# Issuing the four transfers that spread a chunk's h from ScalarE instead of SyncE, in a two-layer cross-interaction kernel on eight cores

## The chip, the cores and the metric

The kernel runs on the 8 cores of one Trainium2 chip. Every core runs the same program on its own eighth of the batch, and no data passes between cores. The metric is the device time in microseconds (us) of the slowest core. The kernel before takes 294.13 us, the median of 2 runs (293.98 and 294.28).

## The reference, cut to what matters

The input holds 1024 samples of 32 fields, each a vector of 64. Two layers follow. Each forms all products of its input rows with the 32 fields, element by element along the 64, contracts them with a weight matrix, adds a bias and takes Relu:

```
x0 = inputs                      # [1024, 32, 64]
h  = inputs                      # 32 rows in layer 0, 64 rows in layer 1
for i in (0, 1):
    z   = einsum('bhd,bmd->bhmd', h, x0).reshape(batch, H * M, 64)
    out = relu(einsum('bcd,oc->bod', z, W[i]) + b[i])          # 128 rows
    if i == 0: h = out[:, :64];  finals.append(out[:, 64:])
    else:      finals.append(out)
return sum(concatenate(finals, axis=1), axis=-1)               # [1024, 192]
```

All of it is in float32. The first 64 rows of layer 0's output are the `h` of layer 1; the other 64, and all 128 of layer 1, are summed over the 64 elements and are the result.

## The kernel before, in words

**Tiling.** A core has 128 samples of 64 elements, 8192 columns, cut into 16 chunks of 512. For each chunk, layer 0 contracts one group of products, the item `(0, c, 0)`, and layer 1 four groups, the items `(1, c, 0)` to `(1, c, 3)`. `ORDER` (L33) fixes the order of the items for all engines: the four of chunk `c`, then layer 0 of chunk `c + 3`. `z`, `zh` and `zl` are rings of four slots (`RING`), one slot an item.

**Who does what.** SyncE (SP) issues the loads. VectorE (DVE) makes the products `z`. ScalarE (ACT) rounds part of them to the shorter float32r format (`high`, L293 and L296, tile `zh`); GpSimd (POOL) subtracts to get the rest (L429, tile `zl`). TensorE (PE) contracts: tiles in full float32 (L563), or as three passes over the high and low parts (L569, L570, L575). A matmul in full float32 takes several passes inside, so the split is there to share the work among engines.

**From layer 0 to layer 1.** When PE has finished layer 0 of a chunk, ACT's `relu_h` (L310) writes its first 64 rows to `h[:, c % 2]` and raises `h_ready`. Layer 1 needs each of those rows on eight partitions. `spread_h` (L244) does that with four transfers within SBUF (L248): transfer `i` takes every fourth row of `h` and writes it eight times into `p_sb[:, c % 2, i]`, 256 KB each. ACT's `fetch_p` (L329) then copies two of the four to PSUM (`p_ps`), from which DVE multiplies them with the fields `qv` (L471). ACT's `sums0` (L316) takes Relu and sum of the other 64 rows in sixteen short instructions.

**What sets the order.** Every engine runs its list in order, and a wait stops all that is behind it in the list. SP's list is written by hand (L250 to L272). The head: fields of chunks 0 and 1 (`load_head`), two quarters of W1, `spread_h(0)`, fields of chunk 2 (`load_head2`), a quarter of W1, the fields and rows of chunk 3 (`load_qv(3)`, L241 and L242; `load_au(3)`, L232), the last quarter of W1, `spread_h(1)`, `load_au(4)`. From there, each turn issues `load_au(c + 5)`, `spread_h(c + 2)` and `load_qv(c + 4)`. SP's `spread_h` waits for `h_ready`; `load_head2` waits for the products of chunk 0, `load_au` for ACT's copy of an earlier `au` (L286), `load_qv` for the last products of an earlier chunk. All these transfers share one queue, q1.

ACT's list is written by hand as well (L350 to L412). From chunk 3 on, a turn is: `high(1, c, 0)`, `fetch(c + 3)`, `relu1(c - 1)`, `high(1, c, 1)`, `fetch_p(c + 1, 0)`, `relu_h(c + 2)`, `high(1, c, 2)`, `high(1, c, 3)`, `sums0(c + 2)`, `high0(c + 3)`, `fetch_p(c + 1, 1)`.

Of the kernel before, what the change touches and what calls it, by code (L numbers as in the profile page):

```python
# [13 lines left out]
N = 512  # L14
H = 64
# [41 lines left out]
def build(nc, fields, spread, w0, w0swap, w1, takes, b0, b1, outT):  # L57
# [21 lines left out]
    with ExitStack() as ctx:  # L79
        def sb(name, shape, dt=F32):  # L80
            return ctx.enter_context(nc.sbuf_tensor(name, shape, dt))
# [4 lines left out]
        def sem(name):  # L86
            return ctx.enter_context(nc.semaphore(name))
# [11 lines left out]
        h = sb("h", [H, 2, N])  # L99
        p_sb = sb("p_sb", [P, 2, 4, N])  # L100
# [52 lines left out]
        h_ready = sem("h_ready")  # L153
        p_spread = [[sem(f"p_spread{s}_{i}") for i in range(4)] for s in range(2)]
# [10 lines left out]
        def slot(item):  # L165
            return turn[item] % RING

        def fields_of(c):
            return c % FIELD_SLOTS
# [17 lines left out]
        @block.sync  # L187
        def _(sp):
            def cols(c):
                return bass.ds(c * N, N)  # L190

            def q_rows(c):
                return bass.AP(fields.tensor, c * N, [[0, 16], [4 * S, 8], [S, 4], [1, N]])

            def load_q_row(c, j, loaded):
                sp.dma_start(qv[:, c, j], bass.AP(fields.tensor, j * S + c * N, [[0, 16], [4 * S, 8], [1, N]])).then_inc(loaded, 16)  # L196

            def load_head_pairs(c):
                sp.dma_start(au[0:PAIRS, c % 2, 1], spread[1, 0:PAIRS, cols(c)]).then_inc(au_loaded[c], 16)
                sp.dma_start(qv[0:PAIRS, c, 4], spread[2, 0:PAIRS, cols(c)]).then_inc(qv_loaded[c], 16)  # L200

            def load_head(c, between=()):

                sp.dma_start(au[:, c, 0], spread[0, :, cols(c)]).then_inc(head_q01_loaded[c], 16)
                for j in (0, 1):
                    load_q_row(c, j, head_q01_loaded[c])
                for dst, src, loaded in between:
                    sp.dma_start(dst, src).then_inc(loaded, 16)
                for j in (2, 3):
                    load_q_row(c, j, head_q23_loaded[c])  # L210
                load_head_pairs(c)

            def load_head2():

                sp.wait_ge(z_ready, turn[0, 0, 0] + 1)
                sp.wait_ge(head_pairs_ready, 1)
                sp.dma_start(au[:, 0, 0], spread[0, :, cols(2)]).then_inc(au_loaded[2], 16)
                sp.dma_start(qv[:, 2, 0:4], q_rows(2)).then_inc(qv_loaded[2], 16)
                load_head_pairs(2)

            def load_w1(i):
                sp.dma_start(w1f[:, 4 * i:4 * i + 4], w1[:, 4 * i:4 * i + 4]).then_inc(w1_loaded[i], 16)  # L222

            def load_au(c):
                if c < HEAD + 2:

                    sp.wait_ge(z_ready, turn[0, c - 2, 0] + 1)
                    sp.wait_ge(head_pairs_ready, c - 1)
                else:

                    sp.wait_ge(au_ready, c - 2 - HEAD + 1)
                sp.dma_start(au[:, c % 2], spread[0:2, :, cols(c)].rearrange("a p n -> p a n")).then_inc(au_loaded[fields_of(c)], 16)  # L232

            def load_qv(c):
                if c >= FIELD_SLOTS:

                    before = (1, c - FIELD_SLOTS, GROUPS - 1)
                    sp.wait_ge(z_ready, turn[before] + 1)
                    if place_count[before]:
                        sp.wait_ge(place_ready, place_count[before])  # L240
                sp.dma_start(qv[:, fields_of(c), 0:4], q_rows(c)).then_inc(qv_loaded[fields_of(c)], 16)  # L241
                sp.dma_start(qv[:, fields_of(c), 4], spread[2, :, cols(c)]).then_inc(qv_loaded[fields_of(c)], 16)  # L242

            def spread_h(c):  # L244

                sp.wait_ge(h_ready, c + 1)
                for i in range(4):
                    sp.dma_start(p_sb[:, c % 2, i], h[i:H:4, c % 2].unsqueeze(1).to_broadcast([H // 4, 8, N])).then_inc(p_spread[c % 2][i], 16)  # L248

            load_head(0, ((staged_w0, w0, w0_loaded), (staged_w0swap, w0swap, w0_loaded)))  # L250
            load_head(1)
            load_w1(1)
            load_w1(0)
            spread_h(0)
            load_head2()
            load_w1(3)
            load_qv(3)
            load_au(3)
            load_w1(2)
            spread_h(1)  # L260
            load_au(4)
            for c in range(CHUNKS - 2):
                if c + 5 < CHUNKS:
                    load_au(c + 5)
                spread_h(c + 2)
                if c + 4 < CHUNKS:
                    load_qv(c + 4)

            sp.wait_ge(sum0_ready, CHUNKS)
            sp.dma_start(outT[0:64, :], sum0[H:P, :]).then_inc(stored, 16)  # L270
            sp.wait_ge(sum1_ready, CHUNKS)
            sp.dma_start(outT[64:192, :], sum1[:, :]).then_inc(stored, 16)  # L272
            sp.wait_ge(stored, 32)

        @block.scalar
        def _(act):
# [11 lines left out]
            def high(item):  # L288

                if pool_lows[item]:  # L290
                    act.wait_ge(z_ready, turn[item] + 1)
                    some = slice(0, pool_lows[item])
                    nc.scalar.activation(zh[:, slot(item), some], z[:, slot(item), some], ACT.Copy).then_inc(zh_ready, 1)  # L293
                if in_place[item]:
                    act.wait_ge(place_ready, place_count[item])
                    nc.scalar.activation(zh[:, slot(item), 3], p_ps[:, item[2]], ACT.Copy).then_inc(place_high_ready, 1)  # L296
# [8 lines left out]
            def bank0(c):  # L305
                return head_bank(c) if c < HEAD else out0[:]

            def relu_h(c):
                act.wait_ge(layer0_done, c + 1)
                nc.scalar.activation(h[:, c % 2], bank0(c)[0:H], ACT.Relu, bias=b0_sb[0:H]).then_inc(h_ready, 1)  # L310

            def sums0(c):

                for b in range(BPC):
                    row = bank0(c)[H:P, b * DIM:(b + 1) * DIM]
                    last = nc.scalar.activation(row, row, ACT.Relu, bias=b0_sb[H:P], accum_out=sum0[H:P, c * BPC + b:c * BPC + b + 1])  # L316
                last.then_inc(sum0_ready, 1)

            def fetch_p(c, half):
                some = slice(2 * half, 2 * half + 2)  # L320
                for i in range(2 * half, 2 * half + 2):
                    act.wait_ge(p_spread[c % 2][i], 16 * (c // 2 + 1))
                if c > 0:

                    before = (1, c - 1, 2 * half + 1)
                    act.wait_ge(z_ready, turn[before] + 1)
                    if place_count[before]:
                        act.wait_ge(place_low_ready, place_count[before])
                nc.scalar.activation(p_ps[:, some], p_sb[:, c % 2, some], ACT.Copy).then_inc(p_ready, 1)  # L329
# [21 lines left out]
            nc.scalar.activation(w0h[:], w0f[:], ACT.Copy).then_inc(w0h_ready, 1)  # L351
            act.wait_ge(small_loaded, 3 * 16)
            relu_h(0)
            sums0(0)
            fetch_first_p()
            relu_h(1)
            fetch_p(0, 1)
            high_w1(W1_SPLIT[0])
            high_w1(W1_SPLIT[1])
            sums0(1)  # L360
            high_w1(W1_SPLIT[2])
            fetch(3)
            high_w1(W1_SPLIT[3])

            relu_h(2)
            fetch_p(1, 0)
            sums0(2)
            high0(3)

# [5 lines left out]
            high((1, 1, 1))  # L375
            high((1, 1, 2))
            relu_h(3)
            sums0(3)
            high((1, 1, 3))
            high0(4)  # L380
# [3 lines left out]
            high((1, 2, 1))  # L384
            fetch(5)
            relu_h(4)
            high((1, 2, 2))
            fetch_p(3, 0)
            high((1, 2, 3))
# [4 lines left out]
            for c in range(3, CHUNKS):  # L394
                high((1, c, 0))
                if c + 3 < CHUNKS:
                    fetch(c + 3)
                relu1(c - 1)
                high((1, c, 1))
                if c + 1 < CHUNKS:  # L400
                    fetch_p(c + 1, 0)
                if c + 2 < CHUNKS:
                    relu_h(c + 2)
                high((1, c, 2))
                high((1, c, 3))
                if c + 2 < CHUNKS:
                    sums0(c + 2)
                if c + 3 < CHUNKS:
                    high0(c + 3)
                if c + 1 < CHUNKS:  # L410
                    fetch_p(c + 1, 1)
# [285 lines left out]
```

## Time and profile before

| | |
|---|---|
| median of the runs | 294.13 us |
| the profiled execution, its own time | 292.99 us |
| its span, slowest core (core 6) | 291.2 us |
| spans of the eight cores | 283.7 to 291.2 us |
| busy: PE, DVE, ACT, POOL | 259.3, 233.8, 220.3, 216.1 us |
| mean granted TensorE clock, by core | 0.953 to 0.970 |

The span runs from the first to the last instruction of a core. The time of a run is 1.8 us longer than that span (292.99 against 291.2). Busy time counts instructions that work on data. The issuing of a transfer is not counted as busy for any engine; it stands in the rows of the engine's own sequencer, as SPq for SyncE.

### The profile page before, as it was taken

Reading aid. Unit: us, or ns where it says so; the run is one execution under the profiler, and the core shown is the slowest. Engines: PE = TensorE matmul, PEld = TensorE weight load, DVE = VectorE, ACT = ScalarE, POOL = GpSimd, SP = SyncE. Lnnn points to the kernel's source line nnn. Section 1 sums busy time; section 2 is a strip of 40 time slices with the busy share of each in tenths; the row PEclk is TensorE's granted clock in tenths of the full one; section 3 lists DMA queues with packets and bytes.
Section 4 is the critical chain, followed back from the end, with each engine's and each line's share of the span. In section 5 each row is a group of like instructions: output and inputs, shape, how many; then the busy total and the mean of one; then the engine's idle time right before and its main releaser. Section 6 shows DMA issues by size and latency. Waiting matters only on the chain.

```text
span 291.2 us, 2823 instructions; the slowest of 8 cores (283.7 to 291.2 us)
## 1 busy us (share of the span) xinstructions
PE 259.3 (89%) x880; PEld 166.6 (57%) x880; DVE 233.8 (80%) x188; ACT 220.3 (76%) x441; POOL 216.1 (74%) x78
## 2 busy tenths in 40 slices
PE   7059840799999999999999999999999999999995
PEld 2023310335657576767766776667676767777763
DVE  0136601979599999999999999999999999999870
ACT  1013630189779999999999999999999999898470
POOL 2000020216789899999999999999999999998993
PEclk9857995699999999999999999999999999999999
DMA  4894988999975998887878787878684946060000
GB/s 84 161 207 136 180 76 164 273 295 222 259 191 157 190 225 171 218 177 215 184 199 192 196 187 198 189 199 188 195 205 110 208 111 144 0 149 0 2 0 9
DMA packets 25099, 47.05 MB, mean 162 GB/s; under 512 B 2124, under 2 KB 2316, under 8 KB 25084
## 3 DMA queue, kind: packets, MB, share of 16 engines
q1 hardware_dynamic: 24988, 46.87, 69.2%
q8 instruction: 7, 0.11, 0.2%
q14 instruction: 8, 0.07, 0.1%
q0 software_dynamic: 96, 0.00, 0.0%
HBM read 29.98 MB, written 0.10 MB: 103 GB/s over the span
## 4 chain that ended last, share of the span: by engine, by line
PE 61%; DMA 13%; SPq 9%; ACT 5%; POOL 5%; DVE 4%; issue 2%; ACTq 0%; DVEq 0%
PE out L563 18%; PE out L575 13%; PE out L569 13%; PE out L570 13%; POOL zl L429 5%; DMA p_sb<-h 5%; DMA qv<-fields 4%; DMA qv<-spread 4%; SPq L196 2%; ACT p_ps L329 1%; DVE z L471 1%; SPq L222 1%; SPq L241 1%; PE out L553 1%; SPq L248 1%
## 5 line engine op out<-in xcount | busy, mean ns | idle before, releaser
L429 POOL TENSOR_TENSOR zl<-z,zh 128x1536 fp32r<-128x1536 f32 (+2 forms) x67 | 208.9, 3153 | 16.1 <-ACT zh L293 15.3
L471 DVE TENSOR_TENSOR z<-p_ps,qv 128x2048 f32<-128x2048 f32 (+1 forms) x63 | 130.9, 2102 | 0.2 <-ACT p_ps L329 0.2
L293 ACT ACTIVATE zh<-z 128x1536 fp32r<-128x1536 f32 (+2 forms) x67 | 89.4, 1341 | 7.1 <-DVE z L471 6.1
L569 PE MATMUL out<-zh,w1h 128*128 128x512 f32 x191 | 76.6, 401 | 0.7 <-ACT r L343 0.6
L570 PE MATMUL out<-zh,w1l 128*128 128x512 f32 x191 | 74.8, 391 | 0.0
L575 PE MATMUL out<-zl,w1h 128*128 128x512 f32 x191 | 68.9, 472 | 0.8 <-POOL zl L429 0.7
L563 PE MATMUL out<-z,w1f 128*128 128x512 f32 x130 | 63.2, 592 | 1.7 <-DVE z L465 1.3
L575 PEld LDWEIGHTS out<-zl,w1h 128*128 128x128 f32 x191 | 35.5, 188 | 25.7 <-issue 16.3
L422 POOL TENSOR_TENSOR w1l<-w1f,w1h 128x512 fp32r<-128x512 f32 x4 | 5.3, 1332 | 53.1 <-ACT w1h L348 53.1
L569 PEld LDWEIGHTS out<-zh,w1h 128*128 128x128 f32 x191 | 35.9, 188 | 10.7 <-issue 1.7
L570 PEld LDWEIGHTS out<-zh,w1l 128*128 128x128 f32 x191 | 35.9, 188 | 8.8 <-issue 1.0
L553 PE MATMUL out<-z,w0f 128*128 128x512 f32 x16 | 13.0, 975 | 23.8 <-DVE z L435 14.7
L563 PEld LDWEIGHTS out<-z,w1f 128*128 128x128 f32 x130 | 24.3, 188 | 16.5 <-issue 11.7
L329 ACT ACTIVATE p_ps<-p_sb 128x1024 f32<-128x1024 f32 x31 | 31.7, 1021 | 2.4 <-DMA p_sb<-h 1.5
L316 ACT ACTIVATE out<-out,b_sb 64x64 f32<-64x64 f32 x120 | 33.0, 275 | 0.4
L435 DVE TENSOR_TENSOR z<-au,qv 128x1024 f32<-128x1024 f32 (+1 forms) x5 | 7.2, 1439 | 30.7 <-DMA qv<-fields 16.2
L451 DVE TENSOR_TENSOR z<-au_ps,qv 128x1536 f32<-128x1536 f32 x13 | 22.8, 1756 | 8.3 <-PE out L575 4.6
L563 PE MATMUL out<-z,w0f 128*128 128x512 f32 x60 | 27.7, 592 | 0.0
L316 ACT ACTIVATION_READ_ACCUMULATOR out<-out,b_sb 64x1 f32 x120 | 23.7, 197 | 0.2
L553 PEld LDWEIGHTS out<-z,w0f 128*128 128x128 f32 x16 | 4.5, 303 | 31.6 <-issue 18.4
L310 ACT ACTIVATE h<-out,b_sb 64x512 f32<-64x512 f32 x15 | 10.2, 677 | 11.5 <-PE out L556 9.9
L286 ACT ACTIVATE au_ps<-au 128x1024 f32<-128x1024 f32 x13 | 13.3, 1024 | 6.3 <-DMA au<-spread 6.2
(53 smaller groups left out, 209.6 us busy)
## 6 DMA issues: line engine op xcount, KB each, us to landing
p_sb<-h SPq DMA_DIRECT2D x64, 256.0 KB, 4.5
qv<-fields SPq DMA_DIRECT2D x14, 1024.0 KB, 10.4
au<-spread SPq DMA_DIRECT2D x13, 512.0 KB, 4.9
qv<-spread SPq DMA_DIRECT2D x13, 256.0 KB, 10.9
qv<-fields SPq DMA_DIRECT2D x8, 256.0 KB, 9.1
w1f<-w SPq DMA_DIRECT2D x4, 256.0 KB, 11.0
au<-spread SPq DMA_DIRECT2D x3, 256.0 KB, 5.8
p_sb<-w SPq DMA_DIRECT2D x1, 320.0 KB, 8.1
```

The lines of the kernel that those rows point to most:

```text
L286: nc.scalar.activation(au_ps[:], au[:, c % 2], ACT.Copy).then_inc(au_ready, 1)
L293: nc.scalar.activation(zh[:, slot(item), some], z[:, slot(item), some], ACT.Copy).then_inc(zh_ready, 1)
L316: last = nc.scalar.activation(row, row, ACT.Relu, bias=b0_sb[H:P], accum_out=sum0[H:P, c * BPC + b:c * BPC + b + 1])
L329: nc.scalar.activation(p_ps[:, some], p_sb[:, c % 2, some], ACT.Copy).then_inc(p_ready, 1)
L429: nc.gpsimd.tensor_tensor(zl[:, slot(item), some], z[:, slot(item), some], zh[:, slot(item), some].bitcast(F32), ALU.subtract).then_inc(zl ...
L451: nc.vector.tensor_tensor(z[:, slot(item), 0:3], au_ps[:, 0].unsqueeze(1).to_broadcast([P, 3, N]), qv[:, fields_of(c), 0:3], ALU.mult).the ...
L471: nc.vector.tensor_tensor(z[:, slot(item), 0:n], p.unsqueeze(1).to_broadcast([P, n, N]), q[:, 0:n], ALU.mult).then_inc(z_ready, 1)
L553: last = nc.tensor.matmul(head_bank(c), w0f[:, j], z[:, slot(item), j], start=j == 0, stop=False)
L563: last = nc.tensor.matmul(out, w[j], z[:, slot(item), j], start=opens and j == 0, stop=closes and j == tiles[-1])
L569: nc.tensor.matmul(out, wh[j], zh[:, slot(item), j], start=opens and j == 0, stop=False)
L570: nc.tensor.matmul(out, wl[j], zh[:, slot(item), j], start=False, stop=False)
L575: last = nc.tensor.matmul(out, wh[j], zl[:, slot(item), j], start=False, stop=closes and j == tiles[-1])
```

## The change

`spread_h` is moved as it is from SP's list to ACT's: the same wait for `h_ready` and the same four transfers with the same shapes and semaphores, now issued by ScalarE on its own queue. In ACT's list each `spread_h(c)` stands directly behind `relu_h(c)`. Nothing takes its place in SP's list.

```
-            def spread_h(c):                                   # SyncE
-                sp.wait_ge(h_ready, c + 1)
-                for i in range(4):
-                    sp.dma_start(p_sb[:, c % 2, i], h[i:H:4, c % 2].unsqueeze(1).to_broadcast([H // 4, 8, N])).then_inc(p_spread[c % 2][i], 16)
...
             load_w1(0)
-            spread_h(0)
             load_head2()
...
             load_w1(2)
-            spread_h(1)
             load_au(4)
             for c in range(CHUNKS - 2):
                 if c + 5 < CHUNKS:
                     load_au(c + 5)
-                spread_h(c + 2)
                 if c + 4 < CHUNKS:
                     load_qv(c + 4)
...
+            def spread_h(c):                                   # ScalarE
+                act.wait_ge(h_ready, c + 1)
+                for i in range(4):
+                    act.dma_start(p_sb[:, c % 2, i], h[i:H:4, c % 2].unsqueeze(1).to_broadcast([H // 4, 8, N])).then_inc(p_spread[c % 2][i], 16)
...
             relu_h(0)
+            spread_h(0)
             sums0(0)
             fetch_first_p()
             relu_h(1)
+            spread_h(1)
             fetch_p(0, 1)
...
             relu_h(2)
+            spread_h(2)
             fetch_p(1, 0)
...
                 if c + 2 < CHUNKS:
                     relu_h(c + 2)
+                    spread_h(c + 2)
                 high((1, c, 2))
                 high((1, c, 3))
```

`spread_h(3)` and `spread_h(4)` follow their `relu_h` in the same way, in the part of ACT's list that is written out ahead of the loop.

## Rows read from the trace of the kernel before

**Rows 1.** The page's own span line and busy times by engine.
```profile
span 291.2 us, 2823 instructions; the slowest of 8 cores (283.7 to 291.2 us)
PE 259.3 (89%) x880; PEld 166.6 (57%) x880; DVE 233.8 (80%) x188; ACT 220.3 (76%) x441; POOL 216.1 (74%) x78
```

**Rows 2.** Stretches: from:to, length, busy time (instructions) by engine, granted clock, DMA share, GB/s.
```profile
62.00:84.00 22.00, 21.86 (x68) 12.47 (x67) 17.50 (x14) 18.71 (x46) 13.27 (x6) 1.00 0.96 248
84.00:114.00 30.00, 28.68 (x106) 19.33 (x105) 29.74 (x26) 29.56 (x58) 27.96 (x9) 1.00 0.79 185
...
143.50:158.50 15.00, 15.00 (x57) 10.55 (x57) 14.37 (x12) 14.21 (x27) 14.57 (x6) 1.00 0.80 197
158.50:173.50 15.00, 15.00 (x56) 10.34 (x55) 14.40 (x12) 14.47 (x29) 14.61 (x5) 1.00 0.80 191
...
277.00:291.00 14.00, 10.73 (x42) 7.50 (x40) 6.12 (x8) 5.57 (x7) 8.94 (x4) 1.00 0.02 5
```

**Rows 3.** Waits of ACT, 114 to 264 us: total us, times, longest.
```profile
ACT zh L293 <- DVE z L471: 3.0, 7, 0.5
ACT h L310 <- PE out L629: 1.7, 4, 0.4
ACT zh L296 <- DVE p_ps L477: 0.6, 3, 0.2
ACT r L343 <- PE out L575: 0.4, 1, 0.4
```

**Rows 4.** Timeline at one chunk's h: start, length, engine, line, [idle before].
```profile
163.51 0.69 ACT L310 ACTIVATE h<-out,b_sb 64x512 f32<-64x512 f32 x1 [0.42 <-PE out L629]
164.10 2.85 ACT L293 ACTIVATE zh<-z 128x1536 fp32r<-128x1536 f32 x2
164.22 3.20 SPq L248 DMA_DIRECT2D p_sb<-h  x4
167.52 1.24 SPq L241 DMA_DIRECT2D qv<-fields  x1
168.81 1.33 SPq L242 DMA_DIRECT2D qv<-spread  x1
162.25 11.72 POOL L429 TENSOR_TENSOR zl<-z,zh 128x1536 fp32r<-128x1536 f32 x4 [0.39 <-ACT zh L293]
```

**Rows 5.** Issues from SP in the whole span: ns min/median/max, then us to landing.
```profile
L248 SPq DMA_DIRECT2D p_sb<-h x64: 529/643/1927, 27.2 to 255.8; - x64
p_sb<-h SPq DMA_DIRECT2D x64, 256.0 KB, 4.5
L232 SPq DMA_DIRECT2D au<-spread x13: 367/373/1252, 43.9 to 205.2; - x13
```

**Rows 6.** Timeline of SP's issues in the head.
```profile
27.23 3.22 SPq L248 DMA_DIRECT2D p_sb<-h  x4
30.57 1.18 SPq L217 DMA_DIRECT2D au<-spread  x1
...
46.55 4.04 SPq L248 DMA_DIRECT2D p_sb<-h  x4
```

**Rows 7.** Timelines of DVE and ACT in the head.
```profile
21.45 0.68 DVE L444 TENSOR_TENSOR h<-au,qv 40x512 f32<-40x512 f32 x1
50.09 2.29 DVE L435 TENSOR_TENSOR z<-au,qv 128x2048 f32<-128x2048 f32 x1 [14.52 <-DMA qv<-spread]
59.43 0.63 ACT L348 ACTIVATE w1h<-w1f 128x512 fp32r<-128x512 f32 x1 [0.26 <-DMA w1f<-w]
60.08 0.68 ACT L310 ACTIVATE h<-out,b_sb 64x512 f32<-64x512 f32 x1
61.37 1.03 ACT L329 ACTIVATE p_ps<-p_sb 128x1024 f32<-128x1024 f32 x1 [0.60 <-issue]
76.98 1.76 DVE L451 TENSOR_TENSOR z<-au_ps,qv 128x1536 f32<-128x1536 f32 x1 [2.92 <-DMA qv<-spread]
```

**Rows 8.** The chain that ended last, one piece: start, us, what.
```profile
47.26 13.51 DMA p_sb<-h
```

**Rows 9.** Stretches of the head on core 6, columns as in the other stretches.
```profile
22.00:27.00 5.00, 5.00 (x8) 1.51 (x7) 2.91 (x4) 0.49 (x1) 0.00 (x0) 0.65 0.54 161
27.00:30.00 3.00, 3.00 (x9) 1.05 (x7) 1.64 (x4) 2.73 (x17) 0.00 (x0) 1.00 0.47 110
30.00:36.00 6.00, 4.70 (x12) 1.99 (x12) 4.55 (x3) 3.45 (x6) 0.00 (x0) 1.00 0.91 181
```

**Rows 10.** ACT's timeline at the end of the span.
```profile
238.59 0.67 ACT L310 ACTIVATE h<-out,b_sb 64x512 f32<-64x512 f32 x1
253.12 0.67 ACT L310 ACTIVATE h<-out,b_sb 64x512 f32<-64x512 f32 x1
264.34 0.69 ACT L343 ACTIVATE r<-out,b_sb 128x512 f32<-128x512 f32 x1 [1.17 <-PE out L575]
276.26 0.69 ACT L343 ACTIVATE r<-out,b_sb 128x512 f32<-128x512 f32 x1 [2.86 <-PE out L575]
287.77 0.69 ACT L343 ACTIVATE r<-out,b_sb 128x512 f32<-128x512 f32 x1 [4.82 <-PE out L575]
```

More of the change, by code:

```diff
@@ L242, in load_qv @@
                 sp.dma_start(qv[:, fields_of(c), 4], spread[2, :, cols(c)]).then_inc(qv_loaded[fields_of(c)], 16)
[L244 to L248, printed above, removed]
             load_head(0, ((staged_w0, w0, w0_loaded), (staged_w0swap, w0swap, w0_loaded)))
@@ L253, in _ @@
             load_w1(0)
-            spread_h(0)
             load_head2()
@@ L259, in _ @@
             load_w1(2)
-            spread_h(1)
             load_au(4)
@@ L264, in _ @@
                     load_au(c + 5)
-                spread_h(c + 2)
                 if c + 4 < CHUNKS:
@@ L310, in relu_h, with spread_h @@
                 nc.scalar.activation(h[:, c % 2], bank0(c)[0:H], ACT.Relu, bias=b0_sb[0:H]).then_inc(h_ready, 1)
+            def spread_h(c):
+                act.wait_ge(h_ready, c + 1)
+                for i in range(4):
+                    act.dma_start(p_sb[:, c % 2, i], h[i:H:4, c % 2].unsqueeze(1).to_broadcast([H // 4, 8, N])).then_inc(p_spread[c % 2][i], 16)
             def sums0(c):
@@ L353, in _ @@
             relu_h(0)
+            spread_h(0)
             sums0(0)
@@ L356, in _ @@
             relu_h(1)
+            spread_h(1)
             fetch_p(0, 1)
@@ L365, in _ @@
             relu_h(2)
+            spread_h(2)
             fetch_p(1, 0)
@@ L377, in _ @@
             relu_h(3)
+            spread_h(3)
             sums0(3)
@@ L386, in _ @@
             relu_h(4)
+            spread_h(4)
             high((1, 2, 2))
@@ L403, in _ @@
                     relu_h(c + 2)
+                    spread_h(c + 2)
                 high((1, c, 2))
```

## The prediction

> **What bounds the kernel now.** I read the page first. PE is busy for 259.3 of 291.2 us and ACT for only 220.3 [rows 1]; by that average ACT has room for more work. The stretches correct this. From 84 us on, all four engines run almost without a gap: in each 15.0 us that one chunk takes, PE is busy for 15.00, ACT for 14.2 to 14.5, DVE for 14.4 and POOL for 14.6 [rows 2]. ACT's low average comes from the head, before 62 us, and from the last 27 us. So PE sets the pace of the steady part and ACT is right behind it. The list of waits says how far behind: from 114 to 264 us ACT waits 3.0 + 1.7 + 0.6 + 0.4 = 5.7 us in ten chunks [rows 3], 0.57 us a chunk. Whatever ACT is given beyond that lengthens the chunk.
>
> The head is another regime. DVE waits 14.52 us for the fields of chunk 2, until 50.09 us, and ACT reaches its Relu of chunk 2 at 60.08 [rows 7]. There the order and speed of transfers decide: the chain runs for 13.51 us through the landing of chunk 1's spread h [rows 8], issued at 46.55 us behind the loads of chunk 3 [rows 6].
>
> **What moves, and its price.** Sixteen sets of four issues leave SP's list, 64 in all [rows 5], and enter ACT's. The transfers and their bytes stay the same. An issue is no busy time in the profile, but while ACT's sequencer makes one, the instructions behind it wait in the same list. Behind each set stand the `high` of groups 2 and 3, `sums0`, `high0` and a `fetch_p`; POOL waits for the `high`, PE for POOL, DVE for the `fetch_p`.
>
> *One set in the steady part.* At chunk 9's h, Relu runs from 163.51 to 164.20 us, SP's first issue starts at 164.22, and the four take 3.20 us, to 167.42; ACT's next instruction had started at 164.10 [rows 4]. On ACT the same four would hold it from 164.10 to 167.42: **3.32 us**, of which 0.12 is the wait for its own Relu to end. The trace has no such issue from ACT, so I bound it. The shortest kind on a hardware queue is the `au` load, median 0.373 us [rows 5]: four make 1.5, and a set 1.6 us. The dearest set is the one at 46.55 us with other loads still under way, 4.04 us [rows 6], 4.2 with the wait. I take 3.32, since it is the same four transfers; at 27.23 us, after SP had been idle, they took 3.22 [rows 6], so the price is not that of a full queue.
>
> *From set to span.* ACT's 0.57 us of waiting is used up first, since what it waits for is made by engines that then have time. The rest, 3.32 − 0.57 = 2.75 us, lengthens the chunk from 15.0 to 17.75 us. ACT is then the engine that sets the pace and PE, POOL and DVE wait for it. POOL is the first to be late: it follows ACT's `high` with 0.39 us of waiting in 11.72 us of work [rows 4] and has no stock to work on. The ring of four slots can put off a stall but not carry it over eleven chunks. Sets 4 to 14 lie in this part, the last at 238.59 us [rows 10]: 11 × 2.75 = **30.3 us**. The ends by the bounds: 11 × (1.6 − 0.57) = 11.3, and 11 × (4.2 − 0.57) = 39.9 us.
>
> *Sets 3 and 15* lie at the edges. In 62 to 84 us ACT is idle for 22.00 − 18.71 = 3.29 us [rows 2], much of it behind DVE's wait of 2.92 us for fields [rows 7], so set 3 costs between nothing and 3.32. Behind set 15, at 253.12 us, ACT waits for PE three times, 1.17 to 4.82 us [rows 10], and can catch up, if PE has not stalled by then. I take half of both, **3.3 us** together; ends 0 and 6.6.
>
> *The head, with sets 0 to 2.* SP no longer waits for `h_ready` ahead of the fields of chunk 2. They were issued at 30.57 us [rows 6]; their other wait, DVE's products, ends at 22.13 (21.45 + 0.68) [rows 7]. So this load and all behind it can be issued up to 8.4 us earlier. But the transfers fill the DMA engines soon: between 22 and 30 us these are idle for 5 × 0.46 + 3 × 0.53 = 3.9 us, and from 30 on they are busy for 0.91 [rows 9]. I let no more than those 3.9 us come forward. ACT's gate is then the last quarter of W1, which landed just before 59.43 [rows 7]: 55.5 us, or up to 1.3 later, since chunk 1's spread h (61.37 − 0.60, so landed at 60.77) now shares the engines ahead of it. Then 0.63 and 0.68 for the two activations, 3.3 for set 2, and the `fetch_p` that stood at 61.37 starts between 60.1 and 61.4. I take **−1 us**; ends −5 (all 8.4 arrive, less set 2) and +3.3 (nothing does). Sets 0 and 1 delay the first `fetch_p` and what follows by up to 6.6 us, which DVE's wait of 14.52 covers even if it shrinks by 3.9; without that cover up to 6.6 us would come on top.
>
> A rule of the Trainium skill bears on this head: "DMA: Bandwidth & Descriptors", section "Issuing engines are not separate DMA queues", says that transfers from any engine run on the same DMA engines, so a second issuer saves only sequencer time. By it the head's term would be the gain from earlier issue alone and a separate queue would add none, 0 to −1 us; the row with a DMA share of 0.91 [rows 9] points the same way.
>
> *SP's list.* Without the four issues `load_qv` can go out up to 3.3 us earlier in each chunk (167.52 against 164.22 [rows 4]). In the steady part nobody waits for it, so that is worth nothing there; around 77 us it may remove the 2.92 us wait [rows 7], which is counted with set 3. POOL's queue is not touched.
>
> *The sum.* 30.3 + 3.3 − 1 = +32.6 us on the profiled execution's 292.99: 325.6. The median of the runs lies 1.1 us above that execution, so I expect **326 us**.
>
> **Rivals.** *The issues cost ACT next to nothing* (faster). If the sequencer handed each on at once, a set would fit into ACT's 0.57 us and only the head's gain would be left: −3.9 us of earlier transfers and −2.9 us of the wait at 77 us, 294.1 − 6.8 = 287 us. The turning point is where 11 × (s − 0.57) equals those 6.8: s = 1.2 us a set, 0.3 an issue. Against it: the shortest of the 64 took 0.529 us, and no `au` load less than 0.367 [rows 5]. I give it 0.07, and 0.05 to prices around the turning point, near 294 to 300 us. The skill's section just named calls the issue time "usually small relative to the DMA itself"; here it is 3.20 us for four beside a median of 4.5 us to landing [rows 4, 5], so the row speaks against counting on that.
>
> *The two issuers get in each other's way* (slower still). So far the set and `load_qv` stand one behind the other in SP's list. Now `load_qv` becomes free to go about when ACT issues. If ACT must wait for both of SP's issues, 1.24 + 1.33 us [rows 4], a set costs up to 5.9 us: 11 × (5.9 − 0.57) = 58.6, with 3.3 − 1 that is 354 us, 355 at the median. For it: issues grow when others are in flight, 4.04 against 3.22 us a set [rows 6]. Against it: the collision need not come in every chunk, and a part of it, 0.8 us a set, is already my upper bound. 0.09. The Trainium skill's "Perfetto Trace Analysis", section "DMA Instruction — HWDGE (DVE, Sync)", states that the hardware descriptor generator is shared by two sequencers and locked by one while it is used, which would be this mechanism; no row here shows a second issuer.
>
> *PE loses its clock.* With ACT in the lead PE is idle for 2.75 of 17.75 us. In the last 14 us PE is busy for only 10.73 and is still granted 1.00 [rows 2], while at 22 to 27 us it was 0.65 [rows 9]. I count this in the upper end of the range, with no case of its own.
>
> **How the numbers follow.** My forecast has 0.79, and all of its range is slower. Its low end is 294.1 + 11.3 + 0 − 1 = 305 us, its high end 294.1 + 39.9 + 6.6 − 1 = 340, with the head's term left at −1, since the ends of all terms seldom meet. That leaves out the cheap rivals, 0.12, and most of the collision rival: just under 2 in 10. A change of 2% is about what a measurement of this kernel can tell from none, 288.2 to 300.0 us here. Faster: 0.07; same: 0.05; slower: 0.88.
>
> **What would show it.** Issues of `p_sb<-h` under ACT's sequencer with a sum near 3.2 us a set; the chunk at about 17.75 us; ACT in the steady part with no waits on other engines, while POOL waits longer for `zh` and PE for `zl`; the Relu of chunk 2 some 3 us earlier than at 60.08. I am wrong if an issue on ACT takes under 0.3 us, if the chunk stays at 15 us with those issues in it, or if a set takes well over 4.2 us.

## The result, and the profile after

The changed kernel takes 327.63 us, the median of 11 runs, against 294.06 us for the kernel before: a ratio of 1.116, interval 1.112 to 1.121. It is slower, as forecast (326 us, range 305 to 340). In some executions the cores of a die show a lower granted clock and take some per cent longer; the times, ratios and core medians of the experiments leave these out.

The slowest core of the profiled run is core 3, with 331.3 us. I read core 6, whose 322.6 us lie near the median of the eight cores, 322.9, beside core 6 of before. That core was the slowest of its execution, 291.2 us against a median of 286.7, and late from the start: this matters where the head is compared.

The page of the profile after, of core 3. In the list of queues the columns are packets, MB and the share of the 16 DMA engines' span; the last line gives KB and us to landing of one issue.

```profile
span 331.3 us, 2823 instructions; the slowest of 8 cores (320.9 to 331.3 us)
PE 275.0 (83%) x880; PEld 167.9 (51%) x880; DVE 233.5 (70%) x188; ACT 218.0 (66%) x441; POOL 215.5 (65%) x78
...
q1 hardware_dynamic: 15772, 30.09, 39.1%
q10 hardware_dynamic: 9216, 16.78, 20.5%
...
ACT 42%; PE 18%; ACTq 14%; DMA 8%; issue 6%; POOL 4%; DVE 4%; SPq 2%; DVEq 0%
...
p_sb<-h ACTq DMA_DIRECT2D x64, 256.0 KB, 6.4
```

The 64 transfers now run on a queue of their own, q10. ACT's busy time has not grown (218.0 us, 220.3 in [rows 1]), yet the chain that ended last runs through ACT and its sequencer (ACTq) for 42% and 14% of the span. Before, PE held 61% of that chain and ACT 5%. Issuing is not busy time, so an engine can bound a kernel at 66% busy.

One chunk in the steady part, core 6: start, length, engine, line. It answers to [rows 4].

```profile
158.87 0.67 ACT L301 ACTIVATE h<-out,b_sb 64x512 f32<-64x512 f32 x1
159.57 3.29 ACTq L307 DMA_DIRECT2D p_sb<-h  x4
162.91 2.87 ACT L284 ACTIVATE zh<-z 128x1536 fp32r<-128x1536 f32 x2 [3.37 <-issue]
...
160.74 0.57 SPq L241 DMA_DIRECT2D qv<-fields  x1
161.35 1.46 SPq L242 DMA_DIRECT2D qv<-spread  x1
```

From the Relu of h to the next `high` it is now 162.91 − 158.87 = 4.04 us; before it was 164.10 − 163.51 = 0.59. The four issues one by one, from the chain of the same core:

```profile
159.57 0.54 ACTq L307
160.15 0.62 ACTq L307
160.79 0.71 ACTq L307
161.54 1.33 ACTq L307
```

The waits of the same core from 114 to 264 us (total us, times, longest):

```profile
ACT zh L284 <- issue: 23.2, 7, 3.4
ACT zh L284 <- DVE z L454: 3.6, 1, 3.6
...
POOL zl L432 <- ACT zh L284: 27.2, 18, 2.7
...
PE out L578 <- POOL zl L432: 13.8, 18, 1.1
```

Eight sets lie in this stretch, and ACT waits eight times, each time behind its issues (the one wait put down to DVE, 3.6 us, has the same length); its waits of [rows 3] are gone. POOL, which had 0.39 us of waiting in 11.72 us of work [rows 4], now waits for ACT, and PE for POOL. The Relu of h of chunks 4 and 15 start at

```profile
87.98 0.68 ACT L301 ACTIVATE h<-out,b_sb 64x512 f32<-64x512 f32 x1
281.96 0.67 ACT L301 ACTIVATE h<-out,b_sb 64x512 f32<-64x512 f32 x1
```

so eleven chunks take 193.98 us, 17.63 each. Before, core 6 had 14.90: the Relu of chunks 3 and 4 start at

```profile
73.29 0.66 ACT L310 ACTIVATE h<-out,b_sb 64x512 f32<-64x512 f32 x1
89.17 0.68 ACT L310 ACTIVATE h<-out,b_sb 64x512 f32<-64x512 f32 x1
```

and that of chunk 15 at 253.12 us [rows 10], 163.95 us later for eleven chunks. Over the eight cores the median chunk went from 14.90 to 17.71 us.

### The profile page after: what moved, and what is told of

It is laid out like the page before. It is cut to its first block, busy times and chain, and to the rows that moved or that the text cites. A ratio compares the mean times of both kernels' runs of the same rounds, so it can differ in the third digit from the quotient of the medians.

```text
span 331.3 us, 2823 instructions; the slowest of 8 cores (320.9 to 331.3 us)
## 1 busy us (share of the span) xinstructions
PE 275.0 (83%) x880; PEld 167.9 (51%) x880; DVE 233.5 (70%) x188; ACT 218.0 (66%) x441; POOL 215.5 (65%) x78
## 4 chain that ended last, share of the span: by engine, by line
ACT 42%; PE 18%; ACTq 14%; DMA 8%; issue 6%; POOL 4%; DVE 4%; SPq 2%; DVEq 0%
ACT zh L284 16%; ACTq L307 14%; ACT out L313 9%; PE out L566 7%; ACT p_ps L326 6%; DMA p_sb<-h 4%; POOL zl L432 4%; DMA qv<-fields 3%; ACT pair_h L294 3%; PE out L578 3%; ACT h L301 3%; ACT au_ps L277 3%; PE out L572 3%; PE out L573 2%; PE out L556 2%
## 5 line engine op out<-in xcount | busy, mean ns | idle before, releaser
L572 PE MATMUL out<-zh,w1h 128*128 128x512 f32 x191 | 78.5, 411 | 10.8 <-ACT zh L284 10.8
L578 PE MATMUL out<-zl,w1h 128*128 128x512 f32 x191 | 66.8, 461 | 18.0 <-POOL zl L432 18.0
L566 PE MATMUL out<-z,w1f 128*128 128x512 f32 x130 | 65.9, 615 | 10.6 <-DVE z L468 10.6
L578 PEld LDWEIGHTS out<-zl,w1h 128*128 128x128 f32 x191 | 34.5, 190 | 50.1 <-POOL zl L432 35.2
L566 PEld LDWEIGHTS out<-z,w1f 128*128 128x128 f32 x130 | 25.3, 196 | 26.4 <-issue 22.8
L489 DVE TENSOR_TENSOR pair_h<-au_ps,pair_h 40x512 fp32r<-40x512 f32 x13 | 9.0, 695 | 34.5 <-ACT pair_h L294 34.5
L485 DVE TENSOR_TENSOR zl<-p_ps,zh 128x512 fp32r<-128x512 f32 x21 | 14.4, 686 | 11.9 <-ACT zh L287 11.9
L566 PEld LDWEIGHTS out<-z,w0f 128*128 128x128 f32 x60 | 11.6, 195 | 13.3 <-issue 12.3
```

What stands on the lines that cost most here:

```text
L566: last = nc.tensor.matmul(out, w[j], z[:, slot(item), j], start=opens and j == 0, stop=closes and j == tiles[-1])
L572: nc.tensor.matmul(out, wh[j], zh[:, slot(item), j], start=opens and j == 0, stop=False)
L578: last = nc.tensor.matmul(out, wh[j], zl[:, slot(item), j], start=False, stop=closes and j == tiles[-1])
```

## Experiments on the price of a set

Four kernels vary what ScalarE issues in the steady part. All issue sets 0 to 3 from SyncE, with SyncE's old list.

**Sets 4 to 15 from ScalarE.**

```
+def ACT_ISSUES(c):                       # transfers of set c that ScalarE issues; SyncE issues the rest
+    return range(4 if c >= 4 else 0)
```

> Sets 0 to 3 are issued from SyncE as before, sets 4 to 15 from ScalarE. Theory (ScalarE's time): the chunk takes 14.9 + 2.75 = 17.65 us from set 4 on, and the head is that of before, so 11 x 2.75 = 30 plus 2 to 3 behind set 15: 294 + 33 = 327 us. Rival (the head carries a part of the loss, as core 3 of the changed kernel reached the Relu of chunk 4 at 95.1 us where core 6 of before had 89.2): this kernel comes out well under the changed kernel's 327.6, near 320.

330.7 us, ratio 1.131 (1.113 to 1.149); chunk 17.72 us, median of the cores. The whole loss is there with the head of before, so the rival, a share of the loss in the head, falls.

**One of four, and two of four** (`range(1 ...)` and `range(2 ...)`).

> From set 4 on, transfer 0 of a set is issued from ScalarE, 1 to 3 from SyncE; sets 0 to 3 as before. Theory: 0.12 + 0.54 + 0.04 = 0.70 us a set, nearly all within ScalarE's 0.57 us of waiting: 11 x 0.13 = 1.4, 295 to 296 us, the same as before within 2%. Rival (in proportion to the transfers on a second queue): a quarter of 33, 302 us.

> From set 4 on, transfers 0 and 1 of a set are issued from ScalarE, 2 and 3 from SyncE; sets 0 to 3 as before. Theory (ScalarE's time beyond its 0.57 us of waiting): 0.12 + 0.54 + 0.04 + 0.60 + 0.02 = 1.32 us a set, 11 x (1.32 - 0.57) = 8.3 us and 1 behind set 15: 303 us. Rival (the loss comes with the transfers that run on a second queue, in proportion): half of 33, 310 us.

One: 295.4 us, ratio 1.009 (1.002 to 1.016), chunk 15.05 us. Two: ratio 1.055 (1.019 to 1.090, from two runs), chunk 16.15 us, more than the 15.65 of the theory. Core 0 shows a part of the reason, first in its chain, then in the timelines of both sequencers:

```profile
134.80 0.54 ACTq L324
...
135.38 1.31 ACTq L324
```

```profile
134.80 1.89 ACTq L324 DMA_DIRECT2D p_sb<-h  x2
134.80 1.18 SPq L254 DMA_DIRECT2D p_sb<-h  x2
136.74 2.86 ACT L299 ACTIVATE zh<-z 128x1536 fp32r<-128x1536 f32 x2 [1.97 <-DVE z L491]
```

ACT's second issue takes 1.31 us where the second of a set took 0.62. Both engines start at 134.80, so it is the fourth of the burst, and in the changed kernel too the fourth was the dear one. This holds for cores 0, 2, 4 and 6, with 1.31 us at the median and chunks of 16.27 to 16.50 us; on the other four the same issue takes 0.75 us, and their chunks are 15.87 to 16.02. To tell "fourth of a burst" from "second of ScalarE", transfers 2 and 3 were left out altogether from set 4 on:

```
-                some = [i for i in range(4) if i not in ACT_ISSUES(c)]    # SyncE
+                some = [] if c >= 4 else range(4)
```

> From set 4 on, transfers 0 and 1 are issued from ScalarE and 2 and 3 are left out, so the second half of each p stays that of chunk 2 or 3. Theory (the fourth issue of a burst is the dear one, 1.24 to 1.33 us, from whichever engine it comes; beside SyncE's two, ScalarE's second was the fourth and took 1.31): now ScalarE's two take 0.54 + 0.60 us, its engine stands still for 1.3 us, and the chunk is 14.9 + 0.75 = 15.65 us instead of 16.4. Rival (the second issue from ScalarE is dear in itself): 1.9 us for the two, chunk 16.4 us as with SyncE's two beside it.

Core 2:

```profile
144.32 0.67 ACT L316 ACTIVATE h<-out,b_sb 64x512 f32<-64x512 f32 x1
145.02 1.19 ACTq L324 DMA_DIRECT2D p_sb<-h  x2
146.26 2.86 ACT L299 ACTIVATE zh<-z 128x1536 fp32r<-128x1536 f32 x2 [1.26 <-DVE z L491]
```

Two issues take 1.19 us when nobody else issues, on this core and at the median of all, and the chunk is 15.78 us at the median of the cores (15.60 on this one), near the 15.65 of the theory. So the second issue from ScalarE is not dear in itself. Why one is dear stays open: on core 0 some pairs took 1.7 to 2.5 us although SyncE issued nothing beside them, and its chunk was 16.08. Its time, 308.5 us in one execution, is that of cores with a late head (the Relu of chunk 4 at 93.96 us on core 5), so I go by the chunks.

**ScalarE stands still, without a second queue.** All issues stay on SyncE; ScalarE makes four idle activations behind the Relu of h of chunks 4 to 15.

```
+            def hold():
+                for _ in range(4):
+                    if held[0]:
+                        act.wait_ge(hold_done, held[0])   # each waits for the one before
+                    nc.scalar.activation(junk[:], w1f[:].rearrange("p t o -> p (t o)")[:, 0:HOLD], ACT.Copy).then_inc(hold_done, 1)
+                    held[0] += 1
...
                     relu_h(c + 2)
+                    hold()
```

> All transfers are issued from SyncE as before; behind relu_h of chunks 4 to 15 ScalarE makes four activations of 128 x 720 into a tile that nobody reads, each waiting for the one before, about 0.82 us each, 3.3 us a chunk. Theory (what counts is that ScalarE stands still for 3.3 us at this place): the chunk takes 17.6 us, the end is at 325 to 329 us, as with the issues. Rival (the loss needs the second queue: later landings, contention of the two issuers): 294 to 300 us.

323.8 us, ratio 1.103 (1.093 to 1.112), chunk 17.37 us on every core:

```profile
152.98 0.68 ACT L313 ACTIVATE h<-out,b_sb 64x512 f32<-64x512 f32 x1
153.55 3.31 ACT L321 ACTIVATE junk<-w1f 128x720 bf16<-128x720 f32 x4
156.76 2.85 ACT L296 ACTIVATE zh<-z 128x1536 fp32r<-128x1536 f32 x2
```

No transfer moved and nearly the whole loss is there. So it is ScalarE's standstill that costs, not later landings or contention. Put side by side, each from one core: the time from Relu to the next `high`, as the mean over the eleven sets 4 to 14, and what it exceeds 0.59 us by.

| | Relu to next `high` | beyond 0.59 | chunk beyond 14.90 | taken up |
|---|---|---|---|---|
| one of four (core 0) | 1.33 | 0.74 | 0.15 | 0.59 |
| two alone (core 2) | 2.00 | 1.41 | 0.70 | 0.71 |
| two beside SyncE's two (core 0) | 2.77 | 2.18 | 1.48 | 0.70 |
| idle activations (core 0) | 3.78 | 3.19 | 2.48 | 0.71 |
| changed kernel (core 6) | 4.02 | 3.43 | 2.73 | 0.70 |

The last column is the waiting that ScalarE had to give away. The prediction read 0.57 us of it from the waits before [rows 3]. In the lower four kernels it is 0.69 to 0.73 us on every one of the eight cores, whatever made ScalarE stand still: each us beyond lengthens the chunk by one us. In the first the standstill hardly exceeds that, and the median of the cores is 0.59.

## Experiments on the place of a set

Sets 4 to 15 from ScalarE as above, but further down its list: at the end of the turn, or behind the two `high` that follow `relu_h`.

```
                 if c + 2 < CHUNKS:
                     relu_h(c + 2)
                 high((1, c, 2))
                 high((1, c, 3))
                 if c + 2 < CHUNKS:
+                    spread_h(c + 2)                     # second kernel: behind the two high
                     sums0(c + 2)
...
                 if c + 1 < CHUNKS:
                     fetch_p(c + 1, 1)
+                if c + 2 < CHUNKS:
+                    spread_h(c + 2)                     # first kernel: end of the turn
```

> As the kernel whose sets 4 to 15 come from ScalarE, but each of these sets stands at the end of ScalarE's turn, behind the last fetch_p, and set 3 too is issued from SyncE. Theory (ScalarE has no time left, wherever the set stands): 3.2 us of issues less 0.57 us of waiting a chunk, 11 x 2.65 + 2 = 31, so 325 us. Rival (the stall does harm because it stands just ahead of the high of groups 2 and 3, which GpSimd waits for): at the end of the turn most of it is hidden, 300 to 310 us.

304.4 us, ratio 1.044 (1.021 to 1.067), chunk 15.48 us. My theory falls: the same 48 issues, and four fifths of the loss in a chunk are gone, 0.58 us against 2.82. The timeline of core 0:

```profile
152.24 0.54 ACTq L324 DMA_DIRECT2D p_sb<-h  x1
...
152.37 0.28 ACT L330 ACTIVATE out<-out,b_sb 64x64 f32<-64x64 f32 x1
...
153.46 0.81 ACTq L324 DMA_DIRECT2D p_sb<-h  x1
153.67 1.03 ACT L309 ACTIVATE pair_h<-au_ps 128x1024 fp32r<-128x1024 f32 x1
154.29 1.16 ACTq L324 DMA_DIRECT2D p_sb<-h  x1
154.72 1.03 ACT L343 ACTIVATE p_ps<-p_sb 128x1024 f32<-128x1024 f32 x1
155.68 1.47 ACT L299 ACTIVATE zh<-z 128x1536 fp32r<-128x1536 f32 x1
```

The issues run while the engine works on `sums0`, `pair_h` and `fetch_p`, which stand ahead of them in the list, and in this chunk the engine goes from one activation to the next without a gap. An issue occupies ScalarE's sequencer; the engine stops only when it runs out of what it was handed before. In other chunks it does run out, as the waits of the same core from 114 to 252 us show:

```profile
ACT zh L299 <- issue: 6.5, 7, 1.5
ACT p_ps L343 <- DMA p_sb<-h: 2.2, 1, 2.2
ACT p_ps L343 <- issue: 1.0, 3, 0.5
```

That is 1.1 us in each of the nine chunks; less the 0.70 that ScalarE had to give away, 0.4 us remain of the 0.53 by which this core's chunk grew. The rival's number fits, too; the next kernel, with the set behind the `high` that GpSimd waits for, tests its reason.

> As the kernel whose sets 4 to 15 come from ScalarE, with each of these sets two steps further down ScalarE's list: behind high of groups 2 and 3 instead of directly behind relu_h. Theory A (an issue holds ScalarE's sequencer, and stops the engine only when nothing stands in front of it that the engine still works on; directly behind relu_h nothing does, since the set waits for that Relu's end): now 2.85 to 3.4 us of activations are under way while the four issues take 3.2 us, so the chunk stays within 0 to 0.6 us of 14.9: 294 to 301 us. Theory B (issues and activations of one engine never run side by side, and the end of the turn was cheaper for another reason, its distance from GpSimd's next work): 11 x 2.65 = 29 us, near 325 us.

316.9 us, ratio 1.081 (1.076 to 1.087), chunk 16.68 us: both theories miss, and so does the reason of the rival above, as 1.78 of the 2.82 us are lost behind those `high` as well. Core 0, with DVE's product for the second `high` (three products in one row, ending at 156.30):

```profile
149.62 6.68 DVE L491 TENSOR_TENSOR z<-p_ps,qv 128x2048 f32<-128x2048 f32 x3
...
156.34 0.55 ACTq L324 DMA_DIRECT2D p_sb<-h  x1
156.42 1.48 ACT L299 ACTIVATE zh<-z 128x1536 fp32r<-128x1536 f32 x1
156.93 3.32 ACTq L324 DMA_DIRECT2D p_sb<-h  x3
160.29 0.28 ACT L330 ACTIVATE out<-out,b_sb 64x64 f32<-64x64 f32 x1 [2.40 <-issue]
```

The first issue starts 0.04 us after DVE's product ends. The sequencer had been held by the `high` that waits for that product; only behind it could it issue, and then 1.48 us of work lay ahead of 3.9 us of issues. 2.4 us of standstill remain, and the chunk grew by 1.72 on this core. So an issue hides behind activations whose waits are already met, and behind no others. Directly behind `relu_h`, where it must wait for that Relu itself, it hides behind nothing.

## Experiments on the head

**Sets 0 to 2 from ScalarE; and sets 0 and 1 alone** (`range(4 if c <= 2 else 0)`, `c <= 1`), the rest from SyncE in the order of the changed kernel.

> Sets 0 to 2 are issued from ScalarE, 3 to 15 from SyncE, whose list is else that of the changed kernel (load_head2 no longer behind a set). It shows the head by itself. Theory of the prediction (earlier loads are worth -1 us with set 2 paid): 290 to 294 us, the Relu of chunk 4 about 1 us earlier than before. Rival (the head lost, since sets 0 and 2 took 6.6 and 4.8 us of issuing beside the loads): the Relu of chunk 4 comes 2 to 4 us later than before, 296 to 299 us.

> Sets 0 and 1 are issued from ScalarE, 2 to 15 from SyncE. Against the kernel with sets 0 to 2 on ScalarE it shows the price of set 2. Theory (set 2 held ScalarE for 4.8 to 6.6 us ahead of the fetch_p of chunk 1, while everything waits for that): 3 to 5 us less, 285 to 288 us. Rival (the transfers, not ScalarE, set the pace there): the same 290 us.

The first: 290.0 us, ratio 0.987 (0.982 to 0.992). In the profiled run the Relu of chunk 2 comes 4.4 us earlier than before (50.31 against 54.68, medians of the cores), that of chunk 3 1.5 us later (69.09 against 67.61), and that of chunk 4 2.2 us earlier again. The stretch between the first two holds set 2, on core 0 of this kernel:

```profile
48.59 0.68 ACT L316 ACTIVATE h<-out,b_sb 64x512 f32<-64x512 f32 x1
49.30 6.01 ACTq L324 DMA_DIRECT2D p_sb<-h  x4
55.44 1.03 ACT L343 ACTIVATE p_ps<-p_sb 128x1024 f32<-128x1024 f32 x1 [6.17 <-issue]
...
67.36 0.66 ACT L316 ACTIVATE h<-out,b_sb 64x512 f32<-64x512 f32 x1
```

With set 2 back on SyncE the same core goes from the Relu of chunk 2 to that of chunk 3 in 60.88 − 48.40 = 12.48 us instead of 18.77. Most of this is made up by the Relu of chunk 4: from that of chunk 2 to there it is 32.1 us at the median of the cores, and 30.0 with set 2 back on SyncE (cores 0 to 3).

**The order of SyncE's list alone**, and the same with set 0 from ScalarE:

```
-            spread_h(0)
             load_head2()
+            spread_h(0)
```

> Nothing on ScalarE's queue; only SyncE's list is changed: load_head2 stands ahead of spread_h(0). Theory (the head waits for load_head2, which SyncE can issue some 8 us earlier; the DMA engines have 3.9 us of idle time there): 288 to 292 us. Rival (the same bytes have to land either way, and chunk 0's h now lands behind 1.4 MB of loads): 294 to 298 us.

> SyncE's list with load_head2 first, as in the kernel that only changes that order, but set 0 is issued from ScalarE, whose queue shares the DMA engines instead of waiting behind the fields of chunk 2; sets 1 to 15 from SyncE. Theory (chunk 0's h lands some 4 us earlier than there, PE and DVE use the wait, and ScalarE has time in the head): 285 to 290 us, 1 to 3 us below the kernel with the order alone. Rival (ScalarE's issues take 3.5 to 6.6 us while the DMA engines are full, and that delays what it does next by as much): no better than the order alone, 288 to 291 us.

> The kernel that only puts load_head2 ahead of spread_h(0) in SyncE's list, once more, beside the two with sets of the head on ScalarE: 0.982 of before, 288 to 290 us, if its gain holds on this chip.

The order alone gives 287.6 us, a ratio of 0.982 (0.976 to 0.989), with set 0 from ScalarE 288.3 us, 0.984 (0.979 to 0.990). Both are faster than the kernel before. The gain of the order alone rests on three runs, 287.45 to 288.48 us. The time of a run is that of its slowest core; the spans of the median core, over all executions, say more (for the repeat and for sets 0 and 1 there are only these):

| from ScalarE | median core | before, same session |
|---|---|---|
| nothing, order alone | 282.50 | 286.05 |
| nothing, order alone, repeat | 282.85 | 286.45 |
| set 0 | 283.45 | 286.45 |
| sets 0 and 1 | 284.45 | 286.45 |
| sets 0 to 2 | 285.90 | 286.05 |

So the head's gain is that of loading chunk 2's fields earlier, the repeat on another chip has it too, and each set that ScalarE issues takes a part of it away. Against before, set 2 costs 1.85 us of it, less than the 3 to 5 expected, and with sets 0 to 2 the median core gains next to nothing. The ratio of 0.987 comes from the slowest core, 2.5 us above the median core there and 5.3 before; why the cores lie closer together was not tested.

## Why the prediction was right, and which of its steps were not

- **What bounds the steady part**: right. ACT had 0.57 us a chunk to give away by the waits; by the kernels it was 0.70, and 0.59 where one transfer moved.
- **One set, 3.32 us**: right in size. The four took 3.29 us, and 162.91 − (158.87 + 0.59) = 3.45 us passed on the engine. The reason given, that all behind an issue waits in the list, was incomplete: it left out what the engine still has ahead. Here that is nothing, so the number held; at the end of the turn it would have been wrong by four fifths.
- **Sets 4 to 14, 30.3 us**: right. Core 6 measured 193.98 − 163.95 = 30.0; by the medians it is 11 × 2.81 = 30.9.
- **Sets 3 and 15, 3.3 us together**: too small. On core 6 chunk 3 to 4 took 18.98 us against 15.88 (+3.1), and from the Relu of chunk 15 to the end it took 40.6 us against 38.1 (+2.5 on every core). The half price for each was the step that failed: full price for both would be 6.6, and they came to 5.6 on core 6. Set 3 was to hide in ACT's idle time of that stretch, but with set 2 ahead of it little of that was left. In the kernel with sets 0 to 2 from ScalarE the stretch lasts 13.36 us at the median of the cores, against 17.04 before; here it lasts 18.96, so set 3 adds 5.6.
- **The head with sets 0 to 2, −1 us**: the sum was near, −0.15 us in the median core of the kernel that moves these three sets alone. One term was mis-sized, set 2: it took 6.58 us of issuing on core 6 instead of 3.3, and 4.1 to 6.9 over the cores. By the prediction's own sign, a set well over 4.2 us, it was wrong about the price in the head. The other term, loads that arrive earlier, came close: the Relu of chunk 2 came 3.5 us earlier at the median of the cores, about 3 were forecast. On core 6 it came 10.4 us earlier, at 49.67, but 7.0 of them were there at the Relu of chunk 0, ahead of the first transfer that moved; first the row of before, then those of after:

```profile
26.51 0.69 ACT L310 ACTIVATE h<-out,b_sb 64x512 f32<-64x512 f32 x1 [9.85 <-PE out L556]
```

```profile
19.51 0.68 ACT L301 ACTIVATE h<-out,b_sb 64x512 f32<-64x512 f32 x1 [5.67 <-PE out L559]
...
49.67 0.69 ACT L301 ACTIVATE h<-out,b_sb 64x512 f32<-64x512 f32 x1
50.38 6.58 ACTq L307 DMA_DIRECT2D p_sb<-h  x4
69.00 0.67 ACT L301 ACTIVATE h<-out,b_sb 64x512 f32<-64x512 f32 x1
```

The cap of 3.9 us read a DMA share of 0.91 as "full" [rows 9]. The median does not contradict the cap, but a share is not a rate. Here is one stretch of core 6 before, with 78 GB/s at a share of 0.89, where [rows 2] has 248 at 0.96 (columns as there):

```profile
36.00:43.00 7.00, 3.50 (x9) 1.23 (x7) 0.00 (x0) 3.06 (x18) 2.48 (x2) 0.97 0.89 78
```

- **The sum**: on core 6, −7.0 ahead of the first moved transfer, −3.4 from there to the Relu of chunk 2, then +6.1 to that of chunk 3 (69.00 − 49.67 against 73.29 − 60.08), +3.1, +30.0 and +2.5: before rounding 31.4 us, which is 322.6 − 291.2. Forecast were 32.6, but this nearness is luck, as 38.4 us remain without the −7.0. Over all executions the median core went from 286.05 and 286.45 us (the two sessions above) to 322.2, by 36 us. The time went up by only 33.6, mostly because the slowest core lies 3.5 us above the median core now and lay 4.4 to 5.3 above it before, which the prediction did not foresee. So the steady part carries the forecast; that the total came within 2 us is in part luck. The low end of the range adds up to 304.4, not 305, and nothing hangs on it.
- **The rivals**: an issue never came near nothing. The issuers' collision did not happen in the steady part: SyncE's issue at 160.74 and ACT's at 160.79 run side by side at 0.57 and 0.71 us, and neither is longer than its like. The Trainium skill, "Perfetto Trace Analysis", section "DMA Instruction — HWDGE (DVE, Sync)", has the descriptor generator locked by one issuer at a time; these two rows differ from that, and the measurement decides. A milder form may exist: with two transfers on each engine, ACT's second took 1.31 us on half the cores and 0.75 on the others, alone 0.62. By "Issuing engines are not separate DMA queues" (the Trainium skill, "DMA: Bandwidth & Descriptors") a second issuer saves only sequencer time; 0.984 against 0.982 in the head agrees, the own queue adding nothing. PE kept its clock: on the slowest core the granted clock was 1.00 in all stretches from 114 to 312 us.

## What to carry to other kernels

Price a moved transfer by how long its issue makes the new engine stand still, not by its landing, and set that against the waits that this engine has per turn in that very stretch; in the steady part here, what exceeded them lengthened every turn. Where a transfer has to be issued from a compute engine, put it behind activations whose waits are already met, not behind the result it sends, and not where the engine has just run dry. If the gain hoped for is an earlier load, reorder the list that holds it first: moving one line on SyncE's list gained 3.6 us in the median core, and sets 0 to 2 on ScalarE gave that back.

## What was not expected of the hardware

- ScalarE's issues run beside its own activations: at 152.24 to 155.45 us four issues and no gap on the engine.
- In the steady part of the changed kernel the four issues of a set take 0.54, 0.62, 0.71 and 1.26 us at the median of the cores. The dear fourth is no rule: with the set at the end of the turn the second took 1.22 us at the median and the third 0.67. What makes an issue dear is not shown.
- In the head, four issues took 4.7 to 6.6 us on core 6 (sets 3 and 2) instead of 3.2. The DMA share does not explain it: set 1 took 3.26 us at a share of 1.06, set 3 4.74 us at 0.64.
